# A six-layer decoder: the two rotary attention layers in their own function, scores by halves, division one step later

## The diff under test

The two rotary layers move into a function of their own, `rope_attention`. The mask is written into a score bank first and the scores are added to it; each of the two banks has its own signal, maximum and exponentials. The scale of the scores is folded into the query weights. In PE's order the scores stand first and the projection last. The turning of the probabilities stands one step later (second half in l0f, all of it in l1a); the product with v in l1a two, the output product of l1a one step later. In l1a the division stands one step later, the probabilities and sums have four buffers, and the output product takes whole float32 operands, one product for three, with no high and low parts made. In l0f the output product stays split. ACT copies the product with v between the two halves of the exponentials in l0f.

```diff
-            "wo": Weights(heads(b[:, 8192:12288]), heads(ra(6144, 10240)), heads(rb(8192, 12288))),
+            "wo": Weights(heads(b[:, 8192:12288])),
...
-                attention(chip, attns[n], own)
+                rope_attention(chip, attns[n], own)
...
-                attention(chip, attns[n], prefetch)
+                rope_attention(chip, attns[n], prefetch)
...
-        B.sums = sb("sums", [P, 2, 8])
+        B.sums = sb("sums", [P, 4, 8])
...
+        B.p_late = B.qko[:, 6 * GW:8 * GW]
+        B.oT32 = B.qko[:, 4 * GW:6 * GW].rearrange("p (b n) -> p b n", b=2)
...
+def rope_attention(chip, L, prefetch):
...
+    PSs = [PS, PV]
...
+    diff = L.out == "norm"
+    halves = 1 if diff else 2
...
+    lag = 6 if diff else 5
...
+    def p_buf(h, a):
+        if not diff:
+            return B.p[:, h % 2, a, :]
+        if a == 1:
+            return B.p[:, h % 2, 1, :]
+        return B.p[:, h, 0, :] if h < 2 else late[:, h - 2, :]
...
+    def split_high(g):
+        nc.scalar.activation(W["wq"].hi[:, :, g * GW:(g + 1) * GW], W["wq"].raw[:, :, g * GW:(g + 1) * GW], ACT.Copy, scale=L.scale)
+        if not diff:
+            nc.scalar.activation(W["wo"].hi[:, 4 * g:4 * g + 4, :], W["wo"].raw[:, 4 * g:4 * g + 4, :], ACT.Copy)
+        nc.scalar.activation(W["wkv"].hi[:, g, :, :], W["wkv"].raw[:, g, :, :], ACT.Copy).then_inc(w_high.sem, 1)
...
+                def score():
+                    h = (g - 2) % N
+                    for a in range(2):
+                        if on(3):
+                            pe.wait_ge(*exped(2 * (s - 3) + 1 + a))
+                        nc.tensor.matmul(PSs[a][:, :], ident_b[:, :], mask[:, :], start=True, stop=False, skip_group_check=True)
+                    pe.wait_ge(*kT_ready(s - 1))
+                    pe.wait_ge(*qT_ready(s - 1))
+                    for b in range(4):
+                        k = 0 if diff else b // 2
+                        for a in range(2):
+                            lo, hi = 64 * a, 64 * a + 64
+                            mm = nc.tensor.matmul(PSs[a][:, b * P:(b + 1) * P], B.qT[lo:hi, h % 2, b * P:(b + 1) * P],
+                                                  B.kT[lo:hi, h % 2, k * P:(k + 1) * P], start=False, stop=(b == 3),
+                                                  skip_group_check=True)
+                            if b == 3:
+                                mm.then_inc(scored.sem, 1)
...
+                def output():
+                    h = (g - lag) % N
+                    pe.wait_ge(*oT_ready(s - lag + 1))
+                    if h == 0:
+                        pe.wait_ge(*y_read(i))
+                    if diff:
+                        for b in range(4):
+                            mm = nc.tensor.matmul(PY[:, 0:D], B.oT32[:, h % 2, b * P:(b + 1) * P], W["wo"].raw[:, h * 4 + b, :],
+                                                  start=(h == 0 and b == 0), stop=(h == N - 1 and b == 3), skip_group_check=True)
+                    else:
+                        mm = product(nc, PY[:, 0:D], [(parts(lambda t: t[:, h % 2, b * P:(b + 1) * P], B.oT),
+                                                       both(lambda t: t[:, h * 4 + b, :], W["wo"])) for b in range(4)],
+                                     first=(h == 0), last=(h == N - 1), skip_group_check=True)
+                    if h == N - 1:
+                        mm.then_inc(y_done.sem, 1)
...
+                    if on(2):
+                        pe.wait_ge(*qT_ready(s - 1))
+                        pe.wait_ge(*kT_ready(s - 1))
+                    for b in range(kw // P):
+                        nc.tensor.transpose(PK[:, 256 + b * P:256 + (b + 1) * P], B.kr[:, b * P:(b + 1) * P], ident[:, :])
+                    for b in range(4):
+                        mm = nc.tensor.transpose(PT1[:, b * P:(b + 1) * P], B.qr[:, b * P:(b + 1) * P], ident[:, :])
+                    mm.then_inc(turned.sem, 1)
+                def output():
+                    h = (g - lag) % N
+                    pe.wait_ge(*oT_ready(s - lag + 1))
+                    if h == 0:
+                        pe.wait_ge(*y_read(i))
+                    if diff:
+                        for b in range(4):
+                            mm = nc.tensor.matmul(PY[:, 0:D], B.oT32[:, h % 2, b * P:(b + 1) * P], W["wo"].raw[:, h * 4 + b, :],
+                                                  start=(h == 0 and b == 0), stop=(h == N - 1 and b == 3), skip_group_check=True)
+                    else:
+                        mm = product(nc, PY[:, 0:D], [(parts(lambda t: t[:, h % 2, b * P:(b + 1) * P], B.oT),
+                                                       both(lambda t: t[:, h * 4 + b, :], W["wo"])) for b in range(4)],
+                                     first=(h == 0), last=(h == N - 1), skip_group_check=True)
+                    if h == N - 1:
+                        mm.then_inc(y_done.sem, 1)
+                def project():
+                    if g == 0:
+                        pe.wait_ge(*xT_ready(i + 1))
+                    if first_tile(i):
+                        pe.wait_ge(*w_split(g + 1))
+                    if on(1):
+                        pe.wait_ge(*q_read(s))
+                    x = lambda t: parts(lambda u: u[:, t * P:(t + 1) * P], B.xT)
+                    product(nc, PQ[:, :], [(x(t), both(lambda w: w[:, t, g * GW:(g + 1) * GW], W["wq"]))
+                                           for t in range(KT)]).then_inc(q_proj.sem, 1)
+                    if on(1):
+                        pe.wait_ge(*k_read(s))
+                        pe.wait_ge(*kT_ready(s))
+                    product(nc, PK[:, 0:256], [(x(t), both(lambda w: w[:, g, t, :], W["wkv"]))
+                                               for t in range(KT)], skip_group_check=True).then_inc(k_proj.sem, 1)
+                    if g == N - 1:
+                        pe.wait_ge(*x_staged(i + 2))
+                        pe.wait_ge(*qT_ready(s))
+                        turn_x()
+                if on(2):
+                    score()
+                if diff:
+                    if on(5):
+                        attend(5)
+                    if on(6):
+                        output()
+                    if on(1):
+                        turn_qk()
+                    if on(4):
+                        turn_p(4, 0)
+                else:
+                    if on(4):
+                        turn_p(4, 1)
+                    if on(5):
+                        output()
+                    if on(4):
+                        attend(4)
+                    if on(1):
+                        turn_qk()
+                    if on(3):
+                        turn_p(3, 0)
+                if on(0):
+                    project()
...
+            def exponentials(s, g, on):
+                h = (g - 2) % N
+                for a in range(2):
+                    act.wait_ge(*nmax(2 * (s - 2) + 1 + a))
+                    if a == 1 and on(4):
+                        act.wait_ge(*(relued(s - 3) if diff else p_turned(2 * (s - 4) + 2)))
+                    for b in range(4):
+                        j = a * 4 + b
+                        e = nc.scalar.activation(p_buf(h, a)[:, b * P:(b + 1) * P], PSs[a][:, b * P:(b + 1) * P],
+                                                 ACT.Exp, bias=B.nm[:, j:j + 1], accum_out=B.sums[:, h, j:j + 1])
+                    e.then_inc(exped.sem, 1)
+                    if a == 0 and not diff and on(4):
+                        copy_oT(s, g, 4)
+            def relu(s, g):
+                h = (g - 3) % N
+                act.wait_ge(*u_ready(s - 2))
+                for b in range(4):
+                    c = slice(b * P, (b + 1) * P)
+                    r = nc.scalar.activation(p_buf(h, 0)[:, c], p_buf(h, 1)[:, c], ACT.Relu, accum_out=B.dsum[:, b:b + 1])
+                r.then_inc(relued.sem, 1)
...
+            def step(i, g, on):
+                s = i * N + g
+                if diff and on(5):
+                    copy_oT(s, g, 5)
+                if on(1):
+                    copy_v(s, g)
+                if on(2):
+                    exponentials(s, g, on)
+                if on(1):
+                    copy_qk(s, g)
+                if diff:
+                    if on(4):
+                        copy_pT(s, 4)
+                    if on(3):
+                        relu(s, g)
+                else:
+                    if on(4) and not on(2):
+                        copy_oT(s, g, 4)
+                    if on(3):
+                        copy_pT(s, 3)
+                    if on(0) and g == 0:
+                        square_x(i + 1)
+                if on(0) and first_tile(i) and g + 1 < N:
+                    split_high(g + 1)
+                if on(0) and g == N - 1:
+                    act.wait_ge(*x_turned(i + 2))
+                    copy_xT()
+                if diff:
+                    if on(0) and g == 0:
+                        new_sum(i + 1)
```

(99 more changed lines are left out.)

323 lines of the change are left out of this document (added).

## What the kernel has to compute

```python
# l0f: 32 query heads of 64, 8 key/value heads, rotary, causal mask
q, k = _rope(q, k)
scores = einsum('bqhd,bkhd->bhqk', q, k) / sqrt(HEAD_DIM)
attn = softmax(where(causal, scores, -1e30), -1)
x = x + einsum('bhqk,bkhd->bqhd', attn, v).reshape(B, S, -1) @ wo
...
# l1a: 16 query heads of 128, 4 key/value heads, rotary, window of 64; q and k are cut in two halves of 64
a1, a2 = softmax(mask(q1 @ k1.T / 8)), softmax(mask(q2 @ k2.T / 8))
diff = relu(a1 - lam * a2)
diff = diff / (sum(diff, -1) + 1e-6)
out = (diff @ v).reshape(B, S, -1) @ Wo
```

## Where the time went without the edit

| | |
|---|---|
| time, median of 3 | 2913.92 us (2913.82 to 2917.25) |
| profiled execution: time, span | 2916.44 us, 2914.7 us |
| PE, PEld, DVE | 2321.4 us (80%), 2026.2 us (70%), 1959.1 us (67%) |
| ACT, POOL | 1656.5 us (57%), 934.1 us (32%) |
| l0f: two consecutive divisions (L796) on DVE start at | 1100.94 us and 1109.82 us |
| l1a: the 256 subtractions (L809, four in a step) start from, to | 1803.4 us, 2358.2 us |

### One profiled run, no edit

How to read it: one execution, slowest core, us unless ns; L and a number is a source line. 1 busy time by engine, 2 the same in 40 slices (tenths; PEclk the granted TensorE clock), 3 DMA queues, 4 the chain that set the end, 5 groups by cost and what they waited for, 6 DMA issues and landing times. The chain is left out here.

```text
span 2914.7 us, 55727 instructions
## 1 busy us (share of the span) xinstructions
PE 2321.4 (80%) x17758; PEld 2026.2 (70%) x17882; DVE 1959.1 (67%) x5284; ACT 1656.5 (57%) x5876; POOL 934.1 (32%) x1072
## 2 busy tenths in 40 slices
PE   1221699999969998998479983888888879999966
PEld 1010599999957777777359983777777769999844
DVE  3876466666667777777677773887887846555544
ACT  3221477777656555565237763777777745555521
POOL 0524233333323333333245534444444300010010
PEclk9555799999989999999679996999999989999988
DMA  5002200000000000000347762111111010000000
GB/s 220 23 26 66 88 6 4 5 4 5 2 1 1 0 0 0 0 0 0 138 135 249 250 189 76 16 14 16 14 15 16 4 35 6 5 5 5 4 1 29
DMA packets 64763, 122.05 MB, mean 42 GB/s; under 512 B 11085, under 2 KB 51312, under 8 KB 62520
## 3 DMA queue, kind: packets, MB, share of 16 engines
q0 software_dynamic: 23568, 63.85, 8.1%
q1 hardware_dynamic: 41128, 57.40, 5.6%
HBM read 99.65 MB, written 24.18 MB: 42 GB/s over the span
## 5 line engine op out<-in xcount | busy, mean ns | idle before, releaser
L571 ACT ACTIVATE p<-bank,nm 128x128 f32<-128x128 f32 x1280 | 451.4, 384 | 41.7 <-DVE nm L748 41.1
L944 POOL TENSOR_TENSOR work<-work 128x512 f32<-128x512 f32 x128 | 163.5, 1277 | 626.2 <-DVE work L677 626.2
L146 PE MATMUL bank<-weights_b_r,qko_r 128*128 128x256 f32 x1792 | 290.6, 290 | 0.0
L571 ACT ACTIVATION_READ_ACCUMULATOR p<-bank,nm 128x1 f32 x1280 | 286.7, 224 | 0.0
L386 PE MATMUL bank<-ident,p 128*128 128x128 f32 x1280 | 205.1, 284 | 80.9 <-DVE p L763 36.7
L738 DVE TENSOR_REDUCE nmr<-bank 128x4 f32<-128x512 f32 x384 | 250.5, 679 | 10.1 <-PE bank L369 9.3
L471 PE MATMUL bank<-work,weights_a 128*128 128x128 f32 x2048 | 253.4, 277 | 1.2 <-ACT qko L602 0.7
L471 PEld LDWEIGHTS bank<-work,weights_a 128*128 128x128 f32 x2048 | 248.2, 194 | 7.6 <-ACT qko L602 0.9
L146 PEld LDWEIGHTS bank<-weights_b_r,qko_r 128*128 128x128 f32 x1792 | 244.5, 193 | 0.6 <-DVE qko_r L732 0.4
L386 PEld LDWEIGHTS bank<-ident,p 128*128 128x128 f32 x1280 | 143.2, 142 | 136.9 <-DVE p L796 55.7
L359 PE MATMUL bank<-qko 64*128 64x128 f32 (+1 forms) x2560 | 219.5, 286 | 8.4 <-ACT p L571 4.2
(11 more groups left out here) (393 smaller groups left out, 5920.1 us busy)
## 6 DMA issues: line engine op xcount, KB each, us to landing
moe_out<-work SPq DMA_DIRECT2D x47, 256.0 KB, 2.7
weights_b<-l0a_wg_in SPq DMA_DIRECT2D x1, 2304.0 KB, 11.1
X<-x_in SPq DMA_DIRECT2D x1, 2048.0 KB, 18.4
weights_a<-l0x_wq_in SPq DMA_DIRECT2D x1, 2048.0 KB, 11.9
weights_a<-l0x_wo_in SPq DMA_DIRECT2D x2, 1024.0 KB, 18.8
work<-ctxT_in SPq DMA_DIRECT2D x32, 64.0 KB, 1.8
work<-ctx_in SPq DMA_DIRECT2D x32, 64.0 KB, 1.7
weights_b<-l0f_wq_in SPq DMA_DIRECT2D x1, 2048.0 KB, 8.7
```

What stands on the lines that cost most here:

```text
L146: mm = nc.tensor.matmul(out, x, y, start=(first and n == 0), stop=(last and n == len(ops) - 1), **kw)
L571: e = nc.scalar.activation(B.p[:, h % 2, a, b * P:(b + 1) * P], PSs[a][:, b * P:(b + 1) * P], ACT.Exp, bias=B.nm[:, j:j + 1], scale=sc, ac ...
L944: nc.gpsimd.tensor_tensor(B.qr[:, :], B.t1[:, :], B.t2[:, :], ALU.add).then_inc(q_roped.sem, 1)
```

## Expected

It took TensorE as l0f's bound and a chain between engines as l1a's. Terms of 26 and 83 us made 109 off 2914, or 2805 us; with stalls 2815 us, range 2765 to 2880.

## On the chip

Run time went down by 4.3%.

The changed kernel takes 2787.89 us (median, 2787.30 to 2790.73), the kernel before 2913.87 us beside it: ratio 0.9567, 95% interval 0.955 to 0.9584, 126 us less. The span of the profiled execution falls from 2914.7 to 2785.6 us.

A forecast was written before the change was run, and what follows sets the result against it.

The forecast's parts named there:

- stalls that could not be seen: Whole kernel: program-order stalls expected to eat some of the 109 us gain, so 2815 us was taken instead of 2805.
- The term for l0f: l0f, 64 steps: TensorE's work stays, idle waiting for the division goes; 8.9 to 8.5 us a step, 26 us in all.
- The term for l1a: l1a, 64 steps: less TensorE and VectorE work, division and relu a step apart; 8.7 to 7.4 us, 83 us in all.
- the floors that the prediction gave: l1a, work per step: TensorE falls from 7.5 to 6.7 us, VectorE from 7.0 to 6.1, ScalarE stays at 6.4.
- ScalarE's program order: l1a: ScalarE in program order, its exponentials held by the maxima, should set about 7.4 us a step.
- The way to a slower kernel: l0f: ScalarE's copy between exponential halves adds 0.5 us a step, l1a gains nothing: 2946 us; chance of slower 0.09.

## Looking back

### Why the prediction was right in the time and partly wrong in its reasons

The forecast was 2815 us within 2765 to 2880; the kernel took 2787.89, and the terms of the forecast summed to 109 us, of which 10 were held back for stalls that could not be seen, where 126 came.

**The main cause.** In both rotary layers the time gained is TensorE's idle time. Its busy time hardly changes (l0f 520.7 us before and 525.6 after, l1a 489.1 and 491.1), while the layers get 45 and 81 us shorter. Before, TensorE was busy for 180 of 200 us in l0f and 172 in l1a; after, for 200 of 200 in both, with no wait in the trace, and the steps fall from 8.90 to 8.19 and from 8.84 to 7.55 us. Two different parts of the rewrite fill it.

In l0f it is the division's place. Put back behind the rotation on VectorE, in the step of its exponentials, it made TensorE wait for VectorE again (28.5 us in 200), and l0f took 9.46 us a step, the kernel 2882.5 us; the new order of TensorE's work with the old place of the division is worse than the kernel before. Whether the later division would do it in the old order too was not tried.

In l1a it is the order within the step, with what came along with it. With every stage of l1a back in the step where it stood before, and only the order and the rest new, l1a took 7.74 us a step: the later stages are worth 0.19 us, and 1.10 of the 1.29 us stay. Of these the whole output product brings about 0.1. The opposite mix, the old order of TensorE, ScalarE and VectorE with the later stages, took 9.42 us a step (2905.46 us in all), more than the kernel before; there ScalarE's copy of v stands behind the product with v and ahead of TensorE's turning of q and k, which the kernel before did not have, so this run shows that the later stages bring nothing without the new order, and not what the order is worth. Which single move of that order does it, and what the mask written first and the scale folded into the weights bring, was not tried apart.

Handing the scores over by halves does nothing that can be measured: with the two halves joined the kernel took 2794.1 us, ratio to before 0.9574 against 0.9567.

**The term for l0f failed by size.** The prediction took the bound rightly (TensorE, 8.0 us of work a step), then counted only the one wait that the profile named first, 0.45 us for the division, and forecast 8.5 us and 26 us in all. All of the idle time went, also the waits for the low part of x and those put down to issue: an undisturbed step is 8.02 us (1057.61 to 1065.63), the mean 8.19, and the layer 45 us shorter. Where work is rearranged and TensorE already has nine tenths, its own work was the better forecast than the sum of named waits.

**The term for l1a came out at its 83 us (81.2 measured), with one wrong step in it.** The prediction took 0.78 us a step off TensorE, because four float32 products were read as 0.90 us against 1.68 for twelve fp32r ones. The row that this rests on counts records, and a float32 product is two records: sixteen records were eight products. Four take 1.73 us in the trace after. With the product split again, the kernel took 2796.75 us and l1a 7.65 us a step, 0.10 more, where 0.78 was forecast; the whole product alone in the kernel before brought 0.08 us a step (2907.35 us). The mistake did no harm only because the forecast of 7.4 us a step did not rest on it: no rows add up to 7.4, and the floors that the prediction gave were 6.7 us for TensorE, 6.1 for VectorE and 6.4 for ScalarE. Without the 0.78 us, TensorE's floor would have stayed at 7.5, above the forecast. The step before was taken too low as well (8.7 us, the 555 us of the subtractions divided by 64 steps, where 8.84 were measured), and the two errors, 0.14 and 0.15 us, cancel in the difference of 1.3. That the term fits is in part luck.

The Trainium skill, "FP8 and Floating Point Precision", section "TensorE Precision Notes", says that true float32 takes four passes through the array. No run here counts passes; what the traces show is 1.73 us for four float32 products and 1.51 to 1.62 us for twelve fp32r ones, so one takes 3.2 to 3.4 times as long as the other, and two records.

**ScalarE's program order was named as what would set l1a's step, and that is half true.** TensorE is full, so it sets the step as well. But with 0.47 us a step taken off TensorE, by leaving out a third of the query projection, the kernel took 2783.47 us, 4 less, which is within the noise, where TensorE alone would have given 60, and l1a stayed at 7.54 us a step. What held it is a ring through ScalarE of 7.48 us, operations that follow one another by a wait or by program order, the first on the last: copy of k, projection of k, scores, product with v, its copy, copy of v, eight exponentials, copy of k. It is not closed by the maxima, as the prediction had it, but by the projection of k, which waits for the copy out of its bank. In the changed kernel this copy starts 0.51 us ahead of the projection that needs it, and 0.48 us are needed: the two bounds lie within 0.03 us.

**The way to a slower kernel**, ScalarE's copy between the halves of the exponentials in l0f, did not come: the stall exists (0.85 us in a step of the trace after), and ScalarE, busy 130 of 200 us, has room for it.

### What to carry to other kernels

Once a rearrangement leaves the main engine without a wait, its own work per step is the time; forecast that sum, and then look for the ring through the other engines that lies next, since taking work off the main engine gives nothing below it. Moving an operation a step later helps only where it stood on the chain with the order as it then is: the same kind of move was worth 1.27 us a step in one layer and 0.19 in the other. Count a matmul's records against the code before a duration per record is taken for a duration per product.

### What the runs showed of the hardware

VectorE's division in l0f, 128x1024 with both inputs in SBUF, takes 1.81 us when GpSimd's additions of the rotation run beside it and 1.22 us when they don't, and one of those additions falls from 1.41 to 0.46 us. First VectorE and GpSimd in the kernel before, then in the kernel after (groups by form in l0f: busy us, mean ns):

```profile
L796 DVE TENSOR_TENSOR p<-p,rs 128x1024 f32<-128x1024 f32 x63 | 113.9, 1807 | 2.1
...
L949 POOL TENSOR_TENSOR work<-t1k,t2k 128x128 f32<-128x128 f32 x62 | 87.4, 1410 | 0.0
```

```profile
L1446 DVE TENSOR_TENSOR p<-p,rs 128x1024 f32<-128x1024 f32 x62 | 75.9, 1224 | 2.1
...
L1594 POOL TENSOR_TENSOR work<-t1k,t2k 128x128 f32<-128x128 f32 x62 | 28.8, 464 | 0.0
```

With the division put back behind the rotation it took 1.81 us again, and the addition 1.43. So part of what the later division is worth in l0f may be that it no longer meets GpSimd; how much of the 1.27 us a step this is was not measured apart. The Trainium skill, "SBUF — State Buffer", section "Who interferes with whom", says that a VectorE instruction with two SBUF inputs contends with a GpSimd one that reads SBUF; the trace agrees, 0.6 us a division.

The granted clock in l1a rose with the filling, from 0.97 to 1.00 in the stretches compared. What its falls cost can be read in the kernel before: from 1904.20 to 1906.40 us it was 0.53, near the lower of its two levels (1.2 of 2.4 GHz), and the twelve fp32r products of that step took 2.61 us (1903.98 to 1906.59); at 1.00 they took 1.60 us (2206.82 to 2208.42). TensorE had been idle for 1.2 and 1.0 us just ahead of the slow ones, but the same two idle times in another step (up to 2214.17 and 2216.13 us) left the clock at 1.00, so these rows don't show what makes it fall. By the 0.97, the clock is worth up to some 0.27 us of l1a's 1.29 us a step, an estimate: 0.03 of 200 us are 6 us, over 22.6 steps. The page of the kernel before has slices of lower clock than its description ahead of the change says: 0.8 where l0f starts, 0.6 where l1a starts and 0.8 where it ends.
